# One core, Trainium2: a transformer block whose probabilities are split and whose results are summed by GpSimd, with the scaling on ScalarE

## The chip, the cores and the metric

The kernel runs on one core of one Trainium2 chip. The metric is the device time of one execution in microseconds (us). The kernel before took 1066.15 us, the median of three runs (1060.33 to 1068.78). The engines are TensorE (PE, with its weight loads as PEld), VectorE (DVE), ScalarE (ACT), GpSimd (POOL) and SyncE (SP), whose queue issues the DMAs.

## The reference, cut to what matters

The block has two halves with a layer norm ahead of each. The change touches the first, causal attention over 2 batches of 1024 tokens, 16 heads of 128:

```
q, k, v = h @ W_Q + b_Q, h @ W_K + b_K, h @ W_V + b_V       # per head
scores  = q @ k.T / sqrt(128), masked to the lower triangle
attn    = softmax(scores)
z       = attn @ v
out     = sum over heads of z @ W_O, + b_O
x       = x + ga * out
...     # layer norm, then 8 small experts, the best 2 per token
```

## The kernel before, in words

Every float32 product is made of three matmuls on a high part and a low part of each operand. So each matrix that goes into TensorE is split: one engine writes the rounded "hi", and another computes "lo", the value minus hi.

The attention works in 8 **pairs** of heads. A pair has 4 **units** (u = 0 to 3: batch 0 with head 0 and 1, batch 1 with head 0 and 1). Even units are u = 0 and 2, odd ones 1 and 3. A unit has 8 **steps**, q = 0 to 7, one for each tile of 128 queries. Tile q has (q+1) x 128 scores in a row, so its operations grow from 128 to 1024 columns. Pairs 1 to 6 are one loop; the first and last are written out.

No scheduler moves anything. Each engine walks the same list of steps in its own program order (`pair` and `schedule`), and semaphores tie the engines together. At step q, with t its running number:

- **TensorE** computes the scores of tile t+2 (`score`; there are two score buffers, so it waits until the exponential of tile t is done), and then the step's *pieces* from the tables `PIECES_EVEN` and `PIECES_ODD`. A "proj" piece projects q or k of the next unit, "v" the values, "wo" multiplies finished z by W_O. These go through two alternating banks, `p_bank`, and each waits until the piece before the last has been read out (`bank_free`, `LEFT`). "z 1" and "z 0" multiply the transposed probabilities by the values for the queries 512 to 1023 of the unit before, and 0 to 511 of this one.
- **VectorE** (L1046 to L1112): the masked maximum of tile t+2 (`maximum`), the reciprocal of the row sum of tile t+1 (`invert`), the lo parts of the step's pieces (`lo_projection`, `lo_values`, `lo_z`) or, for "wo", the sum into `acc` (`add_projected`, L1096), then `half_lo` of tile t (L1104: probabilities x 32768 / row sum, minus the hi half), and last `scale_inverse` of tile t+1 (L1064: 32768 / row sum).
- **ScalarE**: the exponential of tile t+1 (`exponential`, L946), then the hi parts of the pieces, read from PSUM (L955, L960, L972). "Take" below means such a read-out of a bank by ScalarE.
- **GpSimd**: `half_hi` of tile t+1 (L681: scale and round to float16), and at q = 0 of units 1, 2 and 3 the split of the next weights (L692, L694).
- **SyncE** sends both halves of tile t through two transposing DMAs into `pT`, which "z" reads. There are 4 slots of probabilities and of halves; `exponential` of tile t+1 waits until the halves of tile t-3 are made.

After the last pair come the second layer norm and the experts, which the change does not touch.

Of the kernel before, what the change touches and what calls it, by code (L numbers as in the profile page):

```python
# [5 lines left out]
P = 128  # L6
# [31 lines left out]
PIECES_EVEN = [(0, "wo", 0), (1, "wo", 1), (2, "proj", 0), (3, "z", 1), (4, "proj", 1), (5, "z", 0),  # L38
               (6, "wo", 2), (6, "proj", 2), (7, "proj", 3), (7, "wo", 3)]
PIECES_ODD = [(0, "v", 0), (1, "v", 1), (2, "proj", 0), (3, "z", 1), (4, "proj", 1), (5, "z", 0),  # L40
# [8 lines left out]
PIECES_END = [(2, "h2", 0), (3, "z", 1), (3, "h2", 1), (5, "z", 0), (5, "router", 0),  # L49
# [421 lines left out]
def attend(nc, sb, sem, g):  # L471
# [11 lines left out]
    with ExitStack() as scope:  # L483
# [3 lines left out]
        def split(name, shape):  # L487
# [12 lines left out]
        b_o = sbl("b_o", [P, DM])  # L500
        z = [split(f"z{i}", [P, SEQ]) for i in range(2)]
# [71 lines left out]
        LEFT = {"proj": S["proj_lo"], "v": S["v_lo"], "wo": S["wo_added"],  # L573
# [18 lines left out]
        def schedule(first, last):  # L592
# [30 lines left out]
        with nc.Block() as block:  # L623
# [50 lines left out]
            def _(pool):  # L674
                pool_spare = (S["mask_ready"], [pool.alloc_register(f"pool_until_{n}") for n in range(2)])
                def half_hi(i, u, q):
# [25 lines left out]
                def pair(i, first, last):  # L702
                    for u, q, _, _, more in schedule(first, last):
                        if (u, q) == (1, 0):

                            wait_apart(pool, pool_spare, (S["raw_o_in"], 16 * (i + 1)), (S["wo_psum"], wo_to(i - 1, 1, 3)))
                            split_weights(raw_o, w_o_all(), wsplit_to(i, 0))
                        if (u, q) == (2, 0) and not last:

                            wait_apart(pool, pool_spare, (S["raw_qkv_in"], 16 * (i + 1)), (S["v_psum"], v_to(i, 1, 3)))  # L710
                            split_weights(raw_qkv[:, 2, :], w_of(2), wsplit_to(i, 1))
                        if (u, q) == (3, 0) and not last:
                            for kind in range(2):
# [3 lines left out]
                        if more:  # L717
                            half_hi(*after(i, u, q, 1))
                        if first and u == 1 and q in (2, 3, 4, 5):
                            set_acc(q - 2)  # L720
                        if last:
                            towards_experts(u, q)
# [36 lines left out]
                half_hi(0, 0, 0)  # L759
# [8 lines left out]
            def _(pe):  # L768
# [113 lines left out]
                def pair(i, first, last):  # L882
                    for u, q, pieces, ahead, _ in schedule(first, last):
# [48 lines left out]
                for k in range(2, 4):  # L932
                    pe.wait_ge(S["wo_added"], wo_to(PAIRS - 1, 1, k - 2))
# [4 lines left out]
            def _(act):  # L938
# [35 lines left out]

                def hi_h1(bank, i, u, n):
# [18 lines left out]
                TAKE = {"proj": hi_projection, "v": hi_values, "z": hi_z, "h1": hi_h1, "h2": hi_h2}  # L994

                def pair(i, first, last):
                    for u, q, pieces, _, more in schedule(first, last):
                        if more:
# [12 lines left out]
                        for n, what, k in pieces:  # L1011
                            if what in TAKE:
# [23 lines left out]
            def _(dve):  # L1036
# [55 lines left out]
                def add_projected(bank, i, b, k):  # L1092
# [4 lines left out]
                                           op0=ALU.mult, op1=ALU.add).then_inc(S["wo_added"], 1)  # L1097

                def half_lo(i, u, q):

                    s = q % SLOTS
                    wait(dve, S["half_hi"], tiles_to(i, u, q))
                    wait(dve, S["inv_scaled"], tiles_to(i, u, q))
                    v.scalar_tensor_tensor(out=halves[s][:, 1, 0:q + 1, :], in0=probs[s][:, 0:(q + 1) * P].rearrange("p (k n) -> p k n", n=P),  # L1104
                                           scalar=inv_scaled[:, s:s + 1], in1=halves[s][:, 0, 0:q + 1, :],
                                           op0=ALU.mult, op1=ALU.subtract).then_inc(S["half_lo"], 1)
# [90 lines left out]
                def pair(i, first, last):  # L1197
                    for u, q, pieces, ahead, more in schedule(first, last):
# [6 lines left out]
                        if first and (u, q) == (2, 0):  # L1205
                            dve.wait_ge(S["acc_set"], 4)
                        for n, what, k in pieces:
                            TAKE[what](bank_of(n, k), *target(i, u, what, k), k)
# [494 lines left out]
```

## Time and profile before

| | |
|---|---|
| median of three runs | 1066.15 us |
| the profiled execution, its own time | 1069.15 us |
| its span | 1067.2 us |
| PE busy | 947.8 us, 89% of the span |
| DVE busy | 859.8 us, 81% |
| ACT busy | 445.8 us, 42% |
| POOL busy | 352.1 us, 33% |

The span is the stretch from the first to the last instruction, and the time of the execution lies 1.95 us above it. Busy PE overstates the engine: matmuls overlap, and the record of each is longer than the distance to the next. In the timeline the distance between starts tells what a matmul occupies: 0.12 us for 256 columns and 0.23 for 512. PEclk 1.0 in a window is the clock of 2.4 GHz, 0.5 is 1.2 GHz.

The first exponential starts at 36.5 us and the last attention work is near 947 us, so attention has 85% of the span. The loop's pairs are regular: the pair shown below takes 109.3 us.

### The profile page before, as it was taken

Reading aid. Unit: us, or ns where it says so; the run is one execution under the profiler, and the core shown is the slowest. Engines: PE = TensorE matmul, PEld = TensorE weight load, DVE = VectorE, ACT = ScalarE, POOL = GpSimd, SP = SyncE. Lnnn points to the kernel's source line nnn. Section 1 sums busy time; section 2 is a strip of 40 time slices with the busy share of each in tenths; the row PEclk is TensorE's granted clock in tenths of the full one; section 3 lists DMA queues with packets and bytes.
Section 4 is the critical chain, followed back from the end, with each engine's and each line's share of the span. In section 5 each row is a group of like instructions: output and inputs, shape, how many; then the busy total and the mean of one; then the engine's idle time right before and its main releaser. Section 6 shows DMA issues by size and latency. Waiting matters only on the chain. (4 is left out here: it accounts for less than half of the span.)

```text
span 1067.2 us, 19818 instructions
## 1 busy us (share of the span) xinstructions
PE 947.8 (89%) x5441; PEld 757.5 (71%) x5441; DVE 859.8 (81%) x2494; ACT 445.8 (42%) x893; POOL 352.1 (33%) x407
## 2 busy tenths in 40 slices
PE   5899998998999899989999899989998887888997
PEld 5767776776777677767777677767776675767886
DVE  7689888887888778877888788878888879677566
ACT  2454444444444444443444344434444342433432
POOL 2143422241323232322332232323241325235534
PEclk9899999999999999999999999999999998798999
DMA  4255455555444554445444444444447534420001
GB/s 168 56 93 89 87 125 87 90 90 127 91 88 87 122 95 89 88 91 116 90 89 89 110 97 86 90 111 92 88 89 138 121 70 80 81 74 1 21 21 40
DMA packets 322105, 94.84 MB, mean 89 GB/s; under 512 B 312432, under 2 KB 318704, under 8 KB 321904
## 3 DMA queue, kind: packets, MB, share of 16 engines
q1 hardware_dynamic: 322032, 94.08, 42.9%
q14 instruction: 54, 0.44, 0.1%
q8 instruction: 19, 0.31, 0.1%
HBM read 16.42 MB, written 2.10 MB: 17 GB/s over the span
## 5 line engine op out<-in xcount | busy, mean ns | idle before, releaser
L681 POOL TENSOR_SCALAR halves<-probs,inv_sum 128x128 f16<-128x128 f32 (+7 forms) x256 | 194.8, 761 | 607.7 <-DVE inv_sum L1059 593.3
L946 ACT ACTIVATE probs<-s_tile,neg_max 128x128 f32<-128x128 f32 (+7 forms) x256 | 189.1, 739 | 119.6 <-DVE neg_max L1053 116.1
L1104 DVE SCALAR_TENSOR_TENSOR halves<-probs,inv_scaled,halves 128x128 f16<-128x128 f32 (+7 forms) x256 | 229.5, 897 | 0.3
L773 PE MATMUL s_tile<-k_hi,q_hi 128*128 128x512 f32 (+3 forms) x384 | 140.0, 365 | 30.4 <-ACT probs L946 30.3
L773 PE MATMUL z_bank<-pT,v_hi 128*128 128x512 f16 (+3 forms) x384 | 127.3, 331 | 39.6 <-DMA pT<-halves 39.6
L1049 DVE TENSOR_REDUCE m_rest<-s_tile 128x1 f32<-128x128 f32 (+6 forms) x224 | 153.4, 685 | 0.0
L774 PE MATMUL s_tile<-k_lo,q_hi 128*128 128x512 f32 (+3 forms) x384 | 135.2, 352 | 0.0
L775 PE MATMUL s_tile<-k_hi,q_lo 128*128 128x512 f32 (+3 forms) x384 | 134.9, 351 | 0.0
L773 PE MATMUL p_bank<-h_hi,w_qkv_hi 128*128 128x512 f32 x256 | 108.8, 425 | 21.0 <-DVE acc L1096 8.4
L774 PE MATMUL z_bank<-pT,v_hi 128*128 128x512 f16 (+3 forms) x384 | 126.8, 330 | 0.0
L1112 DVE SCALAR_TENSOR_TENSOR z_lo<-z_bank,biases,z_hi 128x512 fp32r<-128x512 f32 x64 | 48.0, 750 | 96.3 <-ACT z_hi L972 96.3
L972 ACT ACTIVATE z_hi<-z_bank,biases 128x512 fp32r<-128x512 f32 x64 | 44.1, 689 | 194.3 <-issue 145.6
L775 PE MATMUL z_bank<-pT,v_lo 128*128 128x512 f16 (+3 forms) x384 | 123.4, 330 | 0.0
L773 PEld LDWEIGHTS s_tile<-k_hi,q_hi 128*128 128x128 f32 x384 | 74.4, 194 | 47.6 <-ACT probs L946 37.9
L774 PE MATMUL p_bank<-h_lo,w_qkv_hi 128*128 128x512 f32 x256 | 103.7, 405 | 0.0
L775 PE MATMUL p_bank<-h_hi,w_qkv_lo 128*128 128x512 f32 x256 | 103.3, 404 | 0.0
L773 PEld LDWEIGHTS z_bank<-pT,v_hi 128*128 128x128 f16 x384 | 37.8, 98 | 82.2 <-issue 53.8
L1046 DVE CUSTOM_DVE_ANT_0 s_tile<-s_tile,mask 128x128 f32<-128x128 f32 x256 | 73.9, 289 | 9.8 <-issue 9.6
L774 PEld LDWEIGHTS s_tile<-k_lo,q_hi 128*128 128x128 f32 x384 | 74.5, 194 | 9.7
L775 PEld LDWEIGHTS s_tile<-k_hi,q_lo 128*128 128x128 f32 x384 | 74.2, 193 | 8.4
L773 PE MATMUL p_bank<-w_o_hi,z_hi 128*128 128x256 f32 x256 | 75.7, 296 | 2.4 <-DVE z_lo L1112 1.7
L955 ACT ACTIVATE q_hi<-p_bank,biases 128x512 fp32r<-128x512 f32 x64 | 44.1, 689 | 79.5 <-issue 56.9
(225 smaller groups left out, 2174.8 us busy)
## 6 DMA issues: line engine op xcount, KB each, us to landing
pT<-halves SPq DMA_TRANSPOSE x512, 2.6
raw<-in_wqkv SPq DMA_DIRECT2D x7, 768.0 KB, 5.3
raw<-in_wo SPq DMA_DIRECT2D x8, 256.0 KB, 3.1
out<-acc SPq DMA_DIRECT2D x3, 512.0 KB, 3.0
acc<-in_x SPq DMA_DIRECT2D x2, 512.0 KB, 5.0
wm<-in_wmod SPq DMA_DIRECT2D x1, 1024.0 KB, 8.9
acc<-in_x SPq DMA_DIRECT2D x1, 1024.0 KB, 11.2
x_first<-in_x SPq DMA_DIRECT2D x1, 1024.0 KB, 7.6
```

What stands on the lines that cost most here:

```text
L681: pool.tensor_scalar(halves[s][:, 0, 0:q + 1, :], probs[s][:, 0:(q + 1) * P].rearrange("p (k n) -> p k n", n=P), inv_sum[:, s:s + 1], P_SC ...
L773: mm(dst, a[0], b[0], start=start, stop=False)
L774: mm(dst, a[0], b[1], start=False, stop=False)
L775: return mm(dst, a[1], b[0], start=False, stop=stop)
L946: nc.scalar.activation(probs[s][:, 0:w], s_tiles[q % 2][:, 0:w], ACT.Exp, bias=neg_max[:, s:s + 1], scale=SCALE, accum_out=row_sum[:, s:s ...
L955: nc.scalar.activation(dst[0][:, :], bank[:, :], ACT.Identity, bias=bias_of(kind, i, u % 2)).then_inc(S["proj_hi"], 1)
L972: nc.scalar.activation(z[head][0][:, c * HALF:(c + 1) * HALF], bank[:, :], ACT.Identity, bias=bias_of(2, i, head)).then_inc(S["z_hi"], 1)
L1046: v.tensor_tensor_reduce(out=diag, in0=diag, in1=mask[:, :], scale=1.0, scalar=-3e38, op0=ALU.add, op1=ALU.max, accum_out=m_diag[:, s:s + ...
L1049: v.tensor_reduce(out=m_rest[:, s:s + 1], in_=t[:, 0:q * P], axis=AX.X, op=ALU.max).then_inc(S["partial_max"], 1)
L1104: v.scalar_tensor_tensor(out=halves[s][:, 1, 0:q + 1, :], in0=probs[s][:, 0:(q + 1) * P].rearrange("p (k n) -> p k n", n=P), scalar=inv_sc ...
L1112: v.scalar_tensor_tensor(out=lo, in0=bank[:, :], scalar=bias_of(2, i, head), in1=hi.bitcast(F32), op0=ALU.add, op1=ALU.subtract).then_inc( ...
```

## The change

ScalarE scales the probabilities in place (`normalise`: x 32768 / row sum, from the reciprocal of `scale_inverse`) as the first thing of each step, ahead of the next exponential. GpSimd then rounds tile t to float16 and subtracts (`halve`: a copy and a tensor_tensor), at step t where `half_hi` stood at step t-1. VectorE's `half_lo` is gone. Each "wo" result is now scaled and read from PSUM by ScalarE into one of two new buffers (`take_projected`), and GpSimd adds it into `acc` one step later; only those of the very last unit stay on VectorE. In the tables, "z 1" moves from step 3 to step 4 and "proj 1" from 4 to 3. Every engine but TensorE handles a "z" piece one step after TensorE makes it (`late`).

```diff
-PIECES_EVEN = [(0, "wo", 0), (1, "wo", 1), (2, "proj", 0), (3, "z", 1), (4, "proj", 1), (5, "z", 0),
+PIECES_EVEN = [(0, "wo", 0), (1, "wo", 1), (2, "proj", 0), (3, "proj", 1), (4, "z", 1), (5, "z", 0),
...
-        LEFT = {"proj": S["proj_lo"], "v": S["v_lo"], "wo": S["wo_added"],
+        LEFT = {"proj": S["proj_lo"], "v": S["v_lo"], "wo": S["wo_out"],
...
-                    pieces = [(n, what, k) for n, (at, what, k) in pieces_of(first, last, u) if at == q]
+                    pieces = [(n, what, k) for n, (at, what, k) in pieces_of(first, last, u) if at + (late and what == "z") == q]
...
# GpSimd
-                    wait_apart(pool, pool_spare, (S["inv_ready"], tiles_to(i, u, q)), (landed[s], n))
-                    pool.tensor_scalar(halves[s][:, 0, 0:q + 1, :], probs[s][:, 0:(q + 1) * P].rearrange("p (k n) -> p k n", n=P),
-                                       inv_sum[:, s:s + 1], P_SCALE, ALU.mult, ALU.mult).then_inc(S["half_hi"], 1)
+                    wait_apart(pool, pool_spare, (S["normed"], tiles_to(i, u, q)), (landed[s], n))
+                    pool.tensor_copy(halves[s][:, 0, 0:q + 1, :], wide).then_inc(S["half_hi"], 1)
+                    wait(pool, S["half_hi"], tiles_to(i, u, q))
+                    pool.tensor_tensor(halves[s][:, 1, 0:q + 1, :], wide, halves[s][:, 0, 0:q + 1, :],
+                                       ALU.subtract).then_inc(S["half_lo"], 1)
+                def add_projected(i, b, k):
...
+                    wait(pool, S["wo_out"], wo_to(i, b, k))
+                    pool.tensor_tensor(dst, dst, projected[k % 2][:, :], ALU.add).then_inc(S["wo_added"], 1)
...
# ScalarE
+                def normalise(i, u, q):
+                    s = q % SLOTS
+                    w = (q + 1) * P
+                    wait(act, S["inv_scaled"], tiles_to(i, u, q))
+                    nc.scalar.activation(probs[s][:, 0:w], probs[s][:, 0:w], ACT.Copy,
+                                         scale=inv_scaled[:, s:s + 1]).then_inc(S["normed"], 1)
+                def take_projected(bank, i, b, k):
+                    wait_apart(act, act_spare, (S["wo_psum"], wo_to(i, b, k)), (S["wo_added"], wo_to(i, b, k) - 2))
+                    nc.scalar.activation(projected[k % 2][:, :], bank[:, :], ACT.Copy,
+                                         scale=v_back[:, bass.ds(i, 1)]).then_inc(S["wo_out"], 1)
...
                     for u, q, pieces, _, more in schedule(first, last):
+                        normalise(i, u, q)
                         if more:
                             exponential(*after(i, u, q, 1))
...
# VectorE
-                        half_lo(i, u, q)
```

ScalarE's order in unit 1 of the first pair, steps 2 to 5, before. `probs,row_sum<-s_tile` is an exponential, `q_hi`, `k_0_hi` and `z_hi` are takes:

```order
L946 ACTIVATE probs,row_sum<-s_tile,neg_max 128x512
L955 ACTIVATE q_hi<-p_bank,biases 128x512
L946 ACTIVATE probs,row_sum<-s_tile,neg_max 128x640
L972 ACTIVATE z_hi<-z_bank,biases 128x512
L946 ACTIVATE probs,row_sum<-s_tile,neg_max 128x768
L955 ACTIVATE k_0_hi<-p_bank,biases 128x512
L946 ACTIVATE probs,row_sum<-s_tile,neg_max 128x896
L972 ACTIVATE z_hi<-z_bank,biases 128x512
```

The same four steps now; `probs<-probs,inv_scaled` is `normalise`:

```order
L995 ACTIVATE probs<-probs,inv_scaled 128x384
L962 ACTIVATE probs,row_sum<-s_tile,neg_max 128x512
L971 ACTIVATE q_hi<-p_bank,biases 128x512
L995 ACTIVATE probs<-probs,inv_scaled 128x512
L962 ACTIVATE probs,row_sum<-s_tile,neg_max 128x640
L971 ACTIVATE k_0_hi<-p_bank,biases 128x512
L995 ACTIVATE probs<-probs,inv_scaled 128x640
L962 ACTIVATE probs,row_sum<-s_tile,neg_max 128x768
L995 ACTIVATE probs<-probs,inv_scaled 128x768
L962 ACTIVATE probs,row_sum<-s_tile,neg_max 128x896
L988 ACTIVATE z_hi<-z_bank,biases 128x512
```

A scaling stands ahead of each exponential, and the first `z_hi` has moved from step 3 to step 5 (the second, from 5 to 6, is just past these rows).

VectorE's order over the end of step 2 and step 3 of the same unit, before, from the lo part of a projection on:

```order
L1083 SCALAR_TENSOR_TENSOR q_lo<-p_bank,biases,q_hi 128x512
L1104 SCALAR_TENSOR_TENSOR halves<-probs,inv_scaled,halves 128x384
L1064 TENSOR_SCALAR inv_scaled<-inv_sum 128x1
L1046 ISA s_tile,m_diag<-s_tile,mask 128x128
L1046 ISA m_diag 128x1
L1049 TENSOR_REDUCE m_rest<-s_tile 128x1
L1053 TENSOR_SCALAR neg_max<-m_diag,m_rest 128x1
L1059 RECIPROCAL inv_sum<-row_sum 128x1
L1112 SCALAR_TENSOR_TENSOR z_lo<-z_bank,biases,z_hi 128x512
L1104 SCALAR_TENSOR_TENSOR halves<-probs,inv_scaled,halves 128x512
L1064 TENSOR_SCALAR inv_scaled<-inv_sum 128x1
```

The end of step 3 in that unit now, and steps 4 and 5:

```order
L1112 SCALAR_TENSOR_TENSOR k_0_lo<-p_bank,biases,k_0_hi 128x512
L1093 TENSOR_SCALAR inv_scaled<-inv_sum 128x1
L1075 ISA s_tile,m_diag<-s_tile,mask 128x128
L1075 ISA m_diag 128x1
L1078 TENSOR_REDUCE m_rest<-s_tile 128x1
L1082 TENSOR_SCALAR neg_max<-m_diag,m_rest 128x1
L1088 RECIPROCAL inv_sum<-row_sum 128x1
L1093 TENSOR_SCALAR inv_scaled<-inv_sum 128x1
L1075 ISA s_tile,m_diag<-s_tile,mask 128x128
L1075 ISA m_diag 128x1
L1078 TENSOR_REDUCE m_rest<-s_tile 128x1
L1082 TENSOR_SCALAR neg_max<-m_diag,m_rest 128x1
```

The `halves` rows are gone, and `inv_scaled`, which `normalise` waits for, still stands behind the lo part of the step's pieces.

## Rows read from the trace of the kernel before

**Rows 1.** The page, sections 1 and 2: busy time, and the span in 40 slices.

```profile
PE 947.8 (89%) x5441; PEld 757.5 (71%) x5441; DVE 859.8 (81%) x2494; ACT 445.8 (42%) x893; POOL 352.1 (33%) x407
```

**Rows 2.** Windows: pair 4's units, pair 5. Length; busy PE, PEld, DVE, ACT, POOL; PEclk.

```profile
471.00:501.10 30.10, 26.33 (x144) 20.56 (x144) 21.93 (x65) 11.01 (x25) 5.85 (x9) 0.94 0.50 114
501.10:526.80 25.70, 24.29 (x144) 19.29 (x144) 21.82 (x66) 12.35 (x27) 8.84 (x11) 1.00 0.47 92
526.80:553.90 27.10, 24.84 (x147) 19.62 (x147) 23.67 (x72) 11.56 (x26) 8.12 (x11) 1.00 0.45 89
553.90:580.40 26.50, 24.65 (x145) 19.30 (x145) 22.87 (x65) 12.40 (x27) 10.65 (x13) 1.00 0.45 89
580.40:689.70 109.30, 100.04 (x579) 78.68 (x579) 90.27 (x266) 47.26 (x99) 33.41 (x41) 0.98 0.47 96
```

**Rows 3.** Waits of PE in pairs 4 and 5: total us, times, longest us.

```profile
PE z_bank L773 <- DMA pT<-halves: 8.3, 8, 1.3
PE s_tile L773 <- ACT probs L946: 7.1, 6, 2.1
```

**Rows 4.** Timeline of VectorE: start us, duration us, instruction [idle before].

```profile
588.15 0.30 DVE L1046 CUSTOM_DVE_ANT_0 s_tile<-s_tile,mask 128x128 f32<-128x128 f32 x1 [1.90 <-issue]
...
653.23 0.75 DVE L1112 SCALAR_TENSOR_TENSOR z_lo<-z_bank,biases,z_hi 128x512 fp32r<-128x512 f32 x1 [1.20 <-ACT z_hi L972]
653.89 0.74 DVE L1104 SCALAR_TENSOR_TENSOR halves<-probs,inv_scaled,halves 128x512 f16<-128x512 f32 x1
654.55 0.15 DVE L1064 TENSOR_SCALAR inv_scaled<-inv_sum 128x1 f32<-128x1 f32 x1
```

**Rows 5.** Timeline of PE: start of z 1, of the score after it.

```profile
674.63 0.39 PE L773 MATMUL z_bank<-pT,v_hi 128*128 128x512 f16 x1
678.84 0.48 PE L773 MATMUL s_tile<-k_hi,q_hi 128*128 128x512 f32 x1
```

**Rows 6.** Timeline of PE and ACT: a bank's last matmul, its take, the next.

```profile
525.68 0.39 PE L775 MATMUL p_bank<-h_hi,w_qkv_lo 128*128 128x512 f32 x1
526.17 0.69 ACT L955 ACTIVATE k_hi<-p_bank,biases 128x512 fp32r<-128x512 f32 x1 [0.70 <-PE p_bank L775]
526.76 0.36 ACT L946 ACTIVATE probs<-s_tile,neg_max 128x128 f32<-128x128 f32 x1
```

**Rows 7.** Groups by shape, ACT: busy us, mean ns of one | idle before.

```profile
L946 ACT ACTIVATE probs<-s_tile,neg_max 128x1024 f32<-128x1024 f32 x32 | 35.5, 1110 | 1.3 <-DVE neg_max L1053 1.3
...
L1416 ACT ACTIVATE up_hi<-p_bank 128x512 fp32r<-128x512 f32 x32 | 19.0, 596 | 51.8 <-PE p_bank L1469 51.8
...
L1407 ACT ACTIVATE w_a_hi<-raw 128x1024 fp32r<-128x1024 f32 x1 | 1.1, 1056 | 0.0
...
L1407 ACT ACTIVATE w_a_hi<-raw 128x512 fp32r<-128x512 f32 x1 | 0.6, 622 | 0.0
```

**Rows 8.** POOL: the page's group of `half_hi`, then groups by shape.

```profile
L681 POOL TENSOR_SCALAR halves<-probs,inv_sum 128x128 f16<-128x128 f32 (+7 forms) x256 | 194.8, 761 | 607.7 <-DVE inv_sum L1059 593.3
...
L694 POOL TENSOR_TENSOR w_qkv_lo<-raw,w_qkv_hi 128x512 fp32r<-128x512 f32 x21 | 27.0, 1286 | 1.7
L694 POOL TENSOR_TENSOR w_o_lo<-raw,w_o_hi 128x512 fp32r<-128x512 f32 x8 | 17.1, 2140 | 0.7
...
L1367 POOL TENSOR_TENSOR acc<-acc,res 128x1024 f32<-128x1024 f32 x3 | 7.2, 2401 | 0.2
...
L692 POOL CAST w_o_hi<-raw 128x512 fp32r<-128x512 f32 x8 | 4.9, 612 | 2.5 <-PE p_bank L775 2.2
```

**Rows 9.** DVE: `half_lo`'s group on the page, and two lines' durations (ns min/median/max).

```profile
L1104 DVE SCALAR_TENSOR_TENSOR halves<-probs,inv_scaled,halves 128x128 f16<-128x128 f32 (+7 forms) x256 | 229.5, 897 | 0.3
L1053 DVE TENSOR_SCALAR neg_max<-m_diag,m_rest x224: 212/214/218, 36.9 to 917.6; 128x1 f32<-128x1 f32 x112
L1064 DVE TENSOR_SCALAR inv_scaled<-inv_sum x256: 139/147/154, 37.2 to 925.8; 128x1 f32<-128x1 f32 x128
```

**Rows 10.** The page, section 6: issues of the transposing DMA, us to landing.

```profile
pT<-halves SPq DMA_TRANSPOSE x512, 2.6
```

More of the change, by code:

```diff
@@ L500, in attend @@
         b_o = sbl("b_o", [P, DM])
+        projected = [sbl(f"projected{n}", [P, 2 * DM]) for n in range(2)]
         z = [split(f"z{i}", [P, SEQ]) for i in range(2)]
@@ L590, in bank_free, with schedule @@
             wait(eng, LEFT[what], COUNT[what](*target(bi, bu, what, k), k))
-        def schedule(first, last):
+        def schedule(first, last, late=True):
             for u in range(UNITS):
                 for q in range(QT):
-                    pieces = [(n, what, k) for n, (at, what, k) in pieces_of(first, last, u) if at == q]
+                    pieces = [(n, what, k) for n, (at, what, k) in pieces_of(first, last, u) if at + (late and what == "z") == q]
                     left = QT * (UNITS - u) - q - 1 if last else QT
@@ L716, in pair @@
                                 split_weights(raw_qkv[:, kind, :], w_of(kind), wsplit_to(i, 2 + kind))
-                        if more:
-                            half_hi(*after(i, u, q, 1))
+                        halve(i, u, q)
                         if first and u == 1 and q in (2, 3, 4, 5):
                             set_acc(q - 2)
+                        for k, at in enumerate(WO_AT):
+                            if (u, q) in ((2, at + 1), (3, at - QT + 1)):
+                                add_projected(i, 0, k)
+                            if not first and (u, q) in ((0, at + 1), (1, at - QT + 1)):
+                                add_projected(i - 1, 1, k)
                         if last:
@@ L758, in _ @@
                                    base=0, pattern=[[-1, P]], channel_multiplier=1).then_inc(S["mask_ready"], 1)
-                half_hi(0, 0, 0)
                 pair(0, True, False)
@@ L882, in pair @@
                 def pair(i, first, last):
-                    for u, q, pieces, ahead, _ in schedule(first, last):
+                    for u, q, pieces, ahead, _ in schedule(first, last, late=False):
                         if ahead:
@@ L932, in _ @@
                 for k in range(2, 4):
[L933 removed]
+                    pe.wait_ge(S["wo_last"], k - 1)
                     out_project(p_bank[(k + 1) % 2], PAIRS - 1, 1, k)
@@ L1011, in pair @@
                         for n, what, k in pieces:
-                            if what in TAKE:
+                            if what in TAKE and not (what == "wo" and last and u == UNITS - 1):
                                 TAKE[what](bank_of(n, k), *target(i, u, what, k), k)
@@ L1096, in add_projected @@
                     v.scalar_tensor_tensor(out=dst, in0=bank[:, :], scalar=v_back[:, bass.ds(i, 1)], in1=dst,
[L1097 to L1106, printed above, removed]
+                                           op0=ALU.mult, op1=ALU.add).then_inc(S["wo_last"], 1)
                 def lo_z(bank, i, u, c):
@@ L1204, in pair @@
                             dve.wait_ge(S["h1_lo"], NORM1_BANKS - EARLY)
-                        if first and (u, q) == (2, 0):
-                            dve.wait_ge(S["acc_set"], 4)
                         for n, what, k in pieces:
-                            TAKE[what](bank_of(n, k), *target(i, u, what, k), k)
+                            if what != "wo" or last and u == UNITS - 1:
+                                TAKE[what](bank_of(n, k), *target(i, u, what, k), k)
                         if not last and (u, q) == NORMS_AT:
                             bound(i)
-                        half_lo(i, u, q)
                         if more:
```

17 lines of the change are left out of this document (11 added, 6 removed).

## The prediction, on record before the changed kernel ran

> **What bounds the kernel now.** I read the page first [rows 1]: PE is busy 89% of the span and DVE 81%, so the average names two suspects. The second view is busy time by stretch [rows 2]: the reader is to see that the loop repeats (109.3 us a pair; units of 30.1, 25.7, 27.1 and 26.5 us) and that DVE works 21.8 to 23.7 us of every unit. PE's busy figure hides slack. By the distances between matmuls (0.46 ns a column: 0.12 us for 256), a unit's matmuls are 36 x 0.175 us for scores, 8 pieces of 1.40, z 1 of 4.2 [rows 5] and z 0 of 1.6 (3,840 columns to z 1's 9,984): 23.3 us. A unit lasts 27.3 on average. PE has 4.0 us of slack in a unit, 16 us in a pair; that is what a change elsewhere could win at most.
>
> The third view is what PE waits for [rows 3]: in two pairs 8.3 us on transposed halves and 7.1 us on exponentials. Both lie behind DVE: the exponential of a tile waits for its maximum, and the landing waits for `half_lo`. So today's cycle runs through DVE, where `half_lo` alone holds 229.5 us [rows 9].
>
> **The change, part by part.**
>
> *Removed from DVE.* `half_lo` (256 x 0.897 us) and 60 of the 64 sums into `acc` (0.73 us each). DVE falls from about 22.6 to 14 us a unit: no longer a bound. Nothing is credited for this by itself; what counts is the next latest path, below.
>
> *Added on ScalarE.* 256 scalings. No row shows float32 in place with a scale from memory. Plain copies from SBUF took 622 ns at 512 columns and 1056 at 1024 [rows 7]; a take with a bias from memory took 0.69 us against 596 ns without [rows 6, 7], so I add 0.09: about 0.38 us at 128 columns rising by 0.11 a tile to 1.15 at 1024. Bounds: without the 0.09, and the exponential's 0.36 to 1.11 plus 0.09. The "wo" takes add 60 x 0.69 us. ScalarE's next instruction starts 0.59 us after a take of 0.69 [rows 6], so I count spacings. ScalarE's load becomes some 5.4 (scalings) + 5.9 (exponentials) + 5.9 (ten takes) = 17.2 us a unit: busy, not full.
>
> *On GpSimd.* For each unit, 8 casts, priced as `half_hi`'s mean of 0.761 us (sum 6.1; the cast of 512 columns at 612 ns says a little less) and subtractions at 1.286 for 512 and 2.40 for 1024 columns [rows 8], so 0.17 + 2.18 ns a column: sum 11.4. A pair is 4 x 17.5 + 8 sums of 1.29 + 4 weight splits of 1.90 = 88 us, with gaps about 93. Under today's 109.3, and I walked its queue: in unit 3, behind two splits and a sum, tile 3's halves end 3 us before z 0 asks for them. The landing of a transposing DMA, 2.6 us [rows 10], just fits in. So it lags and recovers, hidden by the four slots and by z 1 moved a step later. Cost nothing while it stays under about 110 us a pair; the w_o rate (2140 ns for 512 [rows 8]) on all subtractions would make it 88 + 46 + 5 = 139.
>
> That slow rate needs a word. The w_o splits ran beside `half_lo`. After the change `half_lo` is gone, so I take 1286. The Trainium skill (SBUF — State Buffer, "Who interferes with whom") says a VectorE instruction with two SBUF inputs locks GpSimd's reads out for its whole length, and that VectorE's tensor_scalar can enter modes that do so too. By the second half, the tiny `neg_max` and `inv_scaled` could now wait behind GpSimd's long subtractions; the trace shows 212 to 218 and 139 to 154 ns for them, never more [rows 9], so I give this rule no time.
>
> *The new wait, which decides.* ScalarE's scaling of tile t stands ahead of the exponential of t+1 and waits for `inv_scaled` of t. On DVE this stands behind the lo part of step t-1's last piece, which waits for ScalarE's take of that piece. So each step with a piece is now serial: scaling, exponential, takes on ScalarE, then the lo part (0.66 us until `inv_scaled` starts, 0.15 more [rows 4]: 0.02 for the semaphore included, 0.86), and again. Before, ScalarE never waited for `inv_scaled`.
>
> I walk one unit, from the last matmul of z 1 (time 0), even to odd unit. Score 7 to 1.40; 0.26 until its reader starts (525.68 + 0.23 to 526.17 [rows 6]); maximum of 1024 columns 1.45, reciprocal 0.07, lo of z 1 0.66, `inv_scaled` 0.15: scaling of tile 6 starts at 4.0. It spaces 0.94, exponential 7 1.11, three takes 1.88, lo and `inv_scaled` 0.86: scaling 7 at 8.8. Then 1.05 + 0.36, two takes with the first one's lo done meanwhile: scaling 0 at 11.8 (13.0 behind an odd unit, where v 3 has a lo part). TensorE's piece 0 could start only at 11.7, when its bank's lo part was done, so its take is at 13.4: scaling 1 at 15.0. Then 0.39 + 0.58 + take 0.69 + 0.86: scaling 2 at 17.5; 0.50 + 0.69 + 0.69 + 0.86: scaling 3 at 20.3; 0.61 + exponential 4 with its accumulator read 0.90: 21.8. Score 6 takes 1.2, z 1 4.2: 27.3 us. Odd to even comes to 27.1 (no lo parts for "wo", but the 13.0).
>
> A pair: 4 x 27.2 = 108.8; plus 1.7 for `bound` on DVE in unit 2, which stands ahead of `inv_scaled`; plus 3.5 kept for unit 0 (30.1 against 26.5 today: DVE stood still for 1.90 us at 588.15 with nothing to wait for [rows 4], then PE's clock fell: 0.94 in that unit [rows 2]); plus 0.9 for one more low-clock stretch of that kind a pair, half of what unit 0 shows. Sum 114.9, that is +5.6 a pair and for 8 pairs **+45 us**. Prologue, experts and the end: 0 (a "wo" sum or two later on GpSimd, under 1 us).
>
> 1069.15 + 45 = 1114 us for the profiled execution. The median of the runs lies 3 us under the profiled one before, so I predict **1111 us**.
>
> **The rivals.**
>
> *A: faster, because the cycle is shorter than I walked.* For it: DVE loses 8.6 us of work in each unit, and today's waits [rows 3] all lie behind DVE. If scaling t finds `inv_scaled` ready (the lo parts finish while ScalarE is busy elsewhere), the scalings come off the path: about 4.6 us a unit, and PE's 23.3 plus small waits, some 24.6, sets the pace: 4 x 24.6 + 1.7 + 3.5 = 103.6 a pair, -46, 1020 us. It decides once the walk is under 25.8 a unit. Against: program order puts the lo part ahead of `inv_scaled` in seven of eight steps.
>
> *B: no change.* The walk is 1.4 us too long in each unit; 1066 us.
>
> *C: GpSimd is the bound.* The subtraction with a float16 operand has no row. At 2140 ns for 512 columns a pair takes 139 us: +240, 1305 us. It decides above 1.4 times my rate. The Trainium skill (GPSIMD Engine Reference, "Engine selection") speaks against the change just here: two-input elementwise work belongs on VectorE. By its 2.6 cycles an element at 1.2 GHz the subtraction of 1024 columns would be 2.2 us without overhead, an estimate from that page; the trace's 2.40 agrees, and then it stays hidden.
>
> *D: the clock.* PE would be idle 14% of each unit in gaps of 0.4 to 0.8 us. If those cost it the clock for long stretches, as in unit 0, scores and pieces on the path stretch: +3 us a unit, +95, 1160 us. Against: gaps of 0.6 to 1.3 us in units 1 to 3 left it at 1.00 [rows 2, 3].
>
> **How the numbers follow.** My walk 0.56, D 0.09, C 0.05, B 0.12, A 0.18. Own range of the walk: 1 us a unit either way, 1080 to 1145. To hold 8 in 10 the range takes in B, the nearer half of A and D: **1045 to 1165**. Faster or slower begins at 1%, about what a measurement of this kernel can tell: faster 0.19, same 0.13, slower 0.68.
>
> **What would show it.** Right: ScalarE's scaling idle behind `inv_scaled` in most steps, DVE's busy share near 52%, ACT's near 62%, POOL's near 72%, PE waiting for exponentials and for bank read-outs, z no longer waiting for landings, units of 27 to 29 us. Wrong: scalings without idle time before them and units under 26 us (A); GpSimd without gaps and exponentials or z waiting for halves (C); PEclk under 0.9 in the loop (D).

## The result, and the profile after the change

The changed kernel takes **1140.83 us**, the median of four runs (1138.34 to 1141.54); the kernel before took 1067.47 us in four runs beside it (1060.33 to 1069.52). The ratio is 1.070 [1.064, 1.075]: slower. The forecast was 1111 us in a range of 1045 to 1165, so the direction held and 30 of the 73 us were missing from it.

The page of the changed kernel, busy time of each engine (compare [rows 1]), then the costliest group of ScalarE and two of GpSimd (busy us, mean ns of one | idle before them):

```profile
PE 976.4 (86%) x5441; PEld 753.4 (66%) x5441; DVE 658.5 (58%) x2178; ACT 646.4 (57%) x1209; POOL 709.9 (62%) x723
...
L995 ACT ACTIVATE probs<-probs,inv_scaled 128x128 f32<-128x128 f32 (+7 forms) x256 | 198.4, 775 | 299.5 <-DVE inv_scaled L1093 299.5
L683 POOL CAST halves<-probs 128x128 f16<-128x128 f32 (+7 forms) x256 | 170.1, 665 | 310.6 <-ACT probs L995 286.8
L685 POOL TENSOR_TENSOR halves<-probs,halves 128x128 f16<-128x128 f32 (+7 forms) x256 | 329.2, 1286 | 20.5
```

No engine is full: VectorE's busy time fell by 201 us, and PE's share from 89 to 86%. Two idle times stand out: ScalarE stood for 299.5 us ahead of its scalings, each time for `inv_scaled`, and GpSimd for 286.8 us behind those scalings.

The waits of the changed kernel over its whole span (engine, what it was to write, line; the work waited for: total us, times, longest us), answering to [rows 3]:

```profile
ACT probs L995 <- DVE inv_scaled L1093: 299.5, 229, 8.5
...
DVE s_tile L1075 <- PE s_tile L791: 152.4, 82, 5.3
...
PE s_tile L789 <- ACT probs L962: 72.4, 73, 2.5
DVE q_lo L1112 <- ACT q_hi L971: 51.5, 64, 3.1
...
PE p_bank L789 <- POOL w_qkv_lo L707: 6.5, 7, 1.1
```

Read together they are a ring: ScalarE waits for VectorE, VectorE for ScalarE's takes and for scores, and PE for exponentials. One turn of its inner part, between ScalarE and VectorE, in the timelines of ScalarE, VectorE and ScalarE again (start us, duration us [idle before]), unit 1 of pair 4:

```profile
554.49 0.69 ACT L971 ACTIVATE q_hi<-p_bank,biases 128x512 fp32r<-128x512 f32 x1 [0.18 <-issue]
...
555.33 0.75 DVE L1112 SCALAR_TENSOR_TENSOR q_lo<-p_bank,biases,q_hi 128x512 fp32r<-128x512 f32 x1 [0.81 <-ACT q_hi L971]
555.99 0.14 DVE L1093 TENSOR_SCALAR inv_scaled<-inv_sum 128x1 f32<-128x1 f32 x1
...
556.17 0.72 ACT L995 ACTIVATE probs<-probs,inv_scaled 128x512 f32<-128x512 f32 x1 [0.99 <-DVE inv_scaled L1093]
```

The take starts at 554.49 and the next scaling at 556.17, 1.68 us later: the take's own 0.69, 0.15 to the lo part, 0.66 until `inv_scaled` starts, 0.18 until the scaling does. That scaling needs nothing of `q_hi`; it waits only because `inv_scaled` stands behind `q_lo` on VectorE.

Windows of the changed kernel: the four units of pair 4, each from its first exponential to that of the next unit (answering to [rows 2]), then the first pair, the six loop pairs, and all behind them. Length; busy PE, PEld, DVE, ACT, POOL; PEclk, DMA share, GB/s:

```profile
513.40:545.10 31.70, 27.64 (x153) 21.15 (x152) 15.13 (x54) 18.06 (x36) 18.02 (x18) 0.95 0.47 107
545.10:573.50 28.40, 24.75 (x141) 18.34 (x140) 16.19 (x56) 18.06 (x36) 19.71 (x20) 1.00 0.43 86
573.50:604.30 30.80, 27.40 (x154) 20.94 (x154) 16.61 (x60) 18.56 (x36) 19.77 (x20) 0.94 0.38 75
604.30:633.60 29.30, 24.71 (x141) 18.54 (x140) 16.25 (x56) 18.09 (x36) 21.51 (x22) 1.00 0.42 82
...
36.50:158.00 121.50, 102.69 (x547) 76.85 (x546) 73.11 (x252) 76.50 (x143) 74.87 (x78) 0.94 0.40 74
158.00:871.50 713.50, 621.20 (x3467) 468.13 (x3466) 385.12 (x1356) 436.31 (x824) 474.17 (x480) 0.98 0.43 89
871.50:1139.20 267.70, 227.39 (x1317) 185.93 (x1316) 176.76 (x490) 120.37 (x226) 152.18 (x149) 0.91 0.31 63
```

The same stretches before took 107.3, 655.2 and 268.2 us. So the span's +72.0 us is +14.2 in the first pair, +58.3 in the loop (118.9 us a pair against 109.2) and -0.5 behind it. The last pair is in the third stretch: VectorE had the layer norm's extra work there, and its busy time fell from 200.9 to 176.8 us; what paid for the ring in this stretch is taken up further down.

### The profile page after: what moved, and what is told of

The parts are those of the page before. It is cut to its first block and busy times, and to the rows that moved or that the text cites. A ratio compares the mean times of both kernels' runs of the same rounds, so it can differ in the third digit from the quotient of the medians.

```text
span 1139.2 us, 20027 instructions
## 1 busy us (share of the span) xinstructions
PE 976.4 (86%) x5441; PEld 753.4 (66%) x5441; DVE 658.5 (58%) x2178; ACT 646.4 (57%) x1209; POOL 709.9 (62%) x723
## 5 line engine op out<-in xcount | busy, mean ns | idle before, releaser
L995 ACT ACTIVATE probs<-probs,inv_scaled 128x128 f32<-128x128 f32 (+7 forms) x256 | 198.4, 775 | 299.5 <-DVE inv_scaled L1093 299.5
L683 POOL CAST halves<-probs 128x128 f16<-128x128 f32 (+7 forms) x256 | 170.1, 665 | 310.6 <-ACT probs L995 286.8
L685 POOL TENSOR_TENSOR halves<-probs,halves 128x128 f16<-128x128 f32 (+7 forms) x256 | 329.2, 1286 | 20.5
L789 PE MATMUL s_tile<-k_hi,q_hi 128*128 128x512 f32 (+3 forms) x384 | 150.5, 392 | 73.0 <-ACT probs L962 72.4
L962 ACT ACTIVATE probs<-s_tile,neg_max 128x128 f32<-128x128 f32 (+7 forms) x256 | 185.1, 723 | 1.3 <-DVE neg_max L1082 1.3
L791 PE MATMUL s_tile<-k_hi,q_lo 128*128 128x512 f32 (+3 forms) x384 | 137.2, 357 | 0.0
L789 PE MATMUL z_bank<-pT,v_hi 128*128 128x512 f16 (+3 forms) x384 | 129.8, 338 | 7.0 <-DMA pT<-halves 6.2
L790 PE MATMUL z_bank<-pT,v_hi 128*128 128x512 f16 (+3 forms) x384 | 128.4, 334 | 0.0
L1088 DVE RECIPROCAL inv_sum<-row_sum 128x1 f32<-128x1 f32 x256 | 41.2, 161 | 100.2 <-ACT probs L962 96.6
L789 PE MATMUL p_bank<-w_qkv_hi,h_hi 128*128 128x256 f32 x256 | 74.6, 291 | 8.5 <-DVE q_lo L1112 8.0
L1112 DVE SCALAR_TENSOR_TENSOR q_lo<-p_bank,biases,q_hi 128x512 fp32r<-128x512 f32 x64 | 48.1, 751 | 51.5 <-ACT q_hi L971 51.5
## 6 DMA issues: line engine op xcount, KB each, us to landing
acc<-in_x SPq DMA_DIRECT2D x1, 1024.0 KB, 11.3
```

Source lines behind the costliest of these rows:

```text
L683: pool.tensor_copy(halves[s][:, 0, 0:q + 1, :], wide).then_inc(S["half_hi"], 1)
L685: pool.tensor_tensor(halves[s][:, 1, 0:q + 1, :], wide, halves[s][:, 0, 0:q + 1, :], ALU.subtract).then_inc(S["half_lo"], 1)
L789: mm(dst, a[0], b[0], start=start, stop=False)
L790: mm(dst, a[0], b[1], start=False, stop=False)
L791: return mm(dst, a[1], b[0], start=False, stop=stop)
L962: nc.scalar.activation(probs[s][:, 0:w], s_tiles[q % 2][:, 0:w], ACT.Exp, bias=neg_max[:, s:s + 1], scale=SCALE, accum_out=row_sum[:, s:s ...
```

## The experiments

Two theories stood at the start. **The ring**: `inv_scaled` comes too late, and the exponential stands behind the scaling that waits for it. **GpSimd**: its queue, with casts and subtractions added, is the bound (rival C), or holds back the landings. The expectations number them 1 and 2. Theory 3 there is that the later place of z 1 costs the time, and theory 4 that the moved "wo" results carry part of the loss. All ratios are against the kernel before, which ran beside each.

### Taking the ring apart

*`inv_scaled` early.* VectorE makes it right behind the reciprocal, ahead of the pieces' lo parts:

```diff
 invert(*after(i, u, q, 1))
+scale_inverse(*after(i, u, q, 1))
...
-if more:
-    scale_inverse(*after(i, u, q, 1))
```

> The changed kernel with one edit: VectorE computes inv_scaled of tile t+1 right behind its reciprocal, ahead of the lo parts of step t. Theory 1 (the cycle scaling, exponential, takes, lo part, inv_scaled sets the pace, since inv_scaled stands behind the lo part): ScalarE no longer waits for lo parts; the 299.5 us that it stood idle ahead of scalings fall under 100 us, a unit of 28.4 to 31 us becomes 24 to 26, and the time 980 to 1040 us, below the kernel before. Theory 2 (GpSimd's rate or its lag sets the pace: 79 us busy of 119 in a pair, casts and subtractions in series): the order on VectorE does not matter, 1120 to 1145 us. Theory 3 (z 1 moved to step 4 costs the time): also 1120 to 1145 us.

*Exponential first.* ScalarE's exponential of the next tile stands ahead of the scaling:

```diff
-normalise(i, u, q)
 if more:
     exponential(*after(i, u, q, 1))
+normalise(i, u, q)
```

> The changed kernel with one edit: ScalarE computes the exponential of tile t+1 ahead of the scaling of tile t, so the exponential no longer stands behind the wait for inv_scaled. Theory 1: the exponential (0.45 to 1.1 us) runs beside the lo part (0.9 us with inv_scaled), so 0.5 to 0.9 us fall away in seven of eight steps: -4 to -5 us a unit, 985 to 1040 us. Theories 2 (GpSimd's rate) and 3 (the place of z 1): 1120 us or more, or even slower, since the halves come later.

*Both edits:*

> Both edits together: inv_scaled early on VectorE, the exponential ahead of the scaling on ScalarE. Theory 1: either edit alone already opens the cycle, so the two add little to each other: within 20 us of the better one, 975 to 1030 us, with TensorE's own matmuls (23.3 us a unit) and GpSimd (93 us a pair with gaps) next in line. Theory 2: 1120 us or more.

Measured: early `inv_scaled` 1060.59 us, ratio 0.996 [0.992, 0.999]; exponential first 1082.97, 1.015 [1.009, 1.022]; both 1058.66, 0.991 [0.987, 0.995]. The first edit alone takes back all of the 73 us and a little more, the second 58 of them, and the same arithmetic runs on the same engines. The timeline of ScalarE with early `inv_scaled`:

```profile
506.15 0.69 ACT L971 ACTIVATE q_hi<-p_bank,biases 128x512 fp32r<-128x512 f32 x1 [0.50 <-issue]
506.74 0.71 ACT L995 ACTIVATE probs<-probs,inv_scaled 128x512 f32<-128x512 f32 x1
```

The scaling follows the take after 0.59 us, its spacing, where it took 1.68 before. With both edits the wait for `inv_scaled` has left the list, and that for landings has grown. The waits of three kernels, first early `inv_scaled`, then exponential first, then both:

```profile
ACT probs L995 <- DVE inv_scaled L1093: 143.8, 82, 7.8
...
PE z_bank L789 <- DMA pT<-halves: 19.1, 15, 3.3
```

```profile
ACT probs L995 <- DVE inv_scaled L1093: 55.6, 106, 2.1
```

```profile
ACT probs L962 <- DVE neg_max L1082: 129.6, 81, 7.8
...
PE z_bank L789 <- DMA pT<-halves: 36.2, 23, 4.2
...
PE p_bank L789 <- POOL w_qkv_lo L707: 16.0, 7, 2.3
PE s_tile L789 <- ACT probs L962: 15.8, 12, 2.4
```

In the first kernel 143.8 us of waiting for `inv_scaled` are left, where under 100 were expected. They are 82 waits of up to 7.8 us, and with both edits ScalarE has 81 waits of up to 7.8 us ahead of the exponential, for its maximum. So what is left is one stop under two names: ScalarE waits for the maximum of a tile whose score comes late. The kernel before had it too, with 116.1 us.

The ring is shown as the cause: two different edits that open it, one on each engine, each take the loss away or most of it. My hope of some 1000 us for the version without it was not met: it stopped at 1058. z now waits longer for landings, but whether these waits bound it is another question.

### GpSimd's work doubled in part

A second cast of each tile into a spare buffer, between the cast and the subtraction:

```diff
 pool.tensor_copy(halves[s][:, 0, 0:q + 1, :], wide).then_inc(S["half_hi"], 1)
+pool.tensor_copy(again..., wide).then_inc(S["extra"], 1)
+wait(pool, S["extra"], tiles_to(i, u, q))
```

> The changed kernel, and GpSimd makes each cast to float16 a second time into a spare buffer, between the cast and the subtraction: 256 more instructions of 0.67 us, 170 us of work, 21 us a pair, so its busy share goes from 62% to some 77%. Theory 1 (GpSimd is off the path apart from one wait for split weights in unit 3): within 15 us of the changed kernel, 1135 to 1160 us. Theory 2 (GpSimd sets the pace): nearly the whole 170 us shows, 1250 us or more.

Measured 1151.36 us, 1.079 [1.075, 1.083]; the page of this kernel:

```profile
PE 980.9 (85%) x5441; PEld 758.6 (66%) x5441; DVE 670.2 (58%) x2178; ACT 646.8 (56%) x1209; POOL 863.2 (75%) x979
```

GpSimd took 153 us more work, and the kernel 10.5 us more time. So 7% of the added work shows: GpSimd is nearly off the path of the changed kernel, and rival C falls.

### Parts of the change alone

*Only the tables and `late`*, in the kernel before (the lines of the tables and of `late` in the change's diff, and nothing else; odd units and the last pair alike):

```diff
-(2, "proj", 0), (3, "z", 1), (4, "proj", 1), (5, "z", 0)
+(2, "proj", 0), (3, "proj", 1), (4, "z", 1), (5, "z", 0)
```

> The kernel before with only the tables of the change (z 1 at step 4, proj 1 at step 3) and the read-out of z one step later on ScalarE, VectorE and GpSimd; half_lo and the wo sums stay on VectorE. Theory 1 (the pace of the changed kernel comes from the scaling ahead of the exponential): this part alone costs little, since VectorE with 22 to 24 us of work in a unit still sets the pace, and z 0 finds its halves landed: 1040 to 1070 us. Theory 3 (the place of z 1 and its later read-out cost the time): 1100 us or more.

Measured 1039.08 us, 0.974 [0.970, 0.979]: **faster than both kernels**, and the lowest time of this study. Its page, then two of its waits:

```profile
PE 941.6 (91%) x5441; PEld 744.9 (72%) x5441; DVE 870.4 (84%) x2494; ACT 448.7 (43%) x893; POOL 362.4 (35%) x407
```

```profile
PE s_tile L773 <- ACT probs L946: 29.9, 34, 2.6
PE z_bank L773 <- DMA pT<-halves: 8.6, 8, 3.5
```

Before, z's first matmuls waited 39.6 us for landings over the whole span; 31.0 of them are gone, and the kernel gained some 28. It was not z 1, which moved, that had waited: 37.8 of the 39.6 us lay ahead of z 0, which stayed at step 5. Timelines of VectorE and PE in the kernel before show how:

```profile
516.93 0.75 DVE L1112 SCALAR_TENSOR_TENSOR z_lo<-z_bank,biases,z_hi 128x512 fp32r<-128x512 f32 x1 [2.48 <-ACT z_hi L972]
517.60 0.74 DVE L1104 SCALAR_TENSOR_TENSOR halves<-probs,inv_scaled,halves 128x512 f16<-128x512 f32 x1
```

```profile
521.07 0.39 PE L773 MATMUL z_bank<-pT,v_hi 128*128 128x512 f16 x1 [0.91 <-DMA pT<-halves]
```

At step 3 the `half_lo` of tile 3 stood behind the lo part of z 1, for which VectorE waited 2.48 us. It ended at 518.34, and z 0 could start 2.73 us later, about the time to landing of 2.6 us [rows 10]. The waits of VectorE for `z_hi`, before and with the tables alone:

```profile
DVE z_lo L1112 <- ACT z_hi L972: 96.3, 62, 4.2
```

```profile
DVE z_lo L1112 <- ACT z_hi L972: 3.9, 1, 3.9
```

So the kernel before had the fault of the changed one in another place: work that TensorE needs soon stood behind a read-out that it does not depend on. The run does not tell the new place of z 1 and the later read-out apart.

*Everything but the tables*: the changed kernel with tables and `late` as before.

> The changed kernel with its tables and the later read-out of z undone (z 1 at step 3, proj 1 at step 4, read out in the same step); scaling, halves and wo sums stay moved. The tables alone gave the kernel before 27 us (1039.1). Theory 1 with parts that add: 1141 + 27 = 1168 us, 1150 to 1190. If the later read-out of z only helps while VectorE sets the pace, and costs nothing or something here: 1125 to 1150 us. The halves now come a step later than before, so z 1 at step 3 may also wait for them: then above 1190 us.

Measured 1140.52 us, 1.070 [1.065, 1.075], the same as the whole change. The parts don't add. The waits of this kernel say why:

```profile
PE z_bank L789 <- DMA pT<-halves: 8.4, 10, 2.8
```

VectorE again waits 102.5 us for `z_hi`, but no `half_lo` stands behind it now, and the landing is in time (8.4 us of waiting, not 39.6). So the tables are worth nothing there. I had expected the tables' gain to come back as a loss.

*Tables and the "wo" results moved, probabilities as before* (VectorE's `half_lo` back, no scaling on ScalarE):

```diff
-normalise(i, u, q)                       # ScalarE
-halve(i, u, q)                           # GpSimd
+half_hi(*after(i, u, q, 1))
+half_lo(i, u, q)                         # VectorE
```

> The changed kernel with half_hi and half_lo back as before the change (GpSimd rounds, VectorE scales and subtracts) and no scaling on ScalarE; the tables and the wo results on ScalarE and GpSimd stay. Theory 1: the 102 us between the tables alone (1039.1) and the changed kernel (1140.8) all belong to the scaling in front of the exponential, and the wo move by itself helps, since VectorE sets the pace there (84% busy) and loses 60 x 0.73 = 44 us: 1010 to 1040 us. Theory 4 (the wo takes on ScalarE or the sums on GpSimd carry part of the loss): above 1045 us.

Measured 1046.7 us, 0.979 [0.973, 0.984]. The way from before to after is then 1067 → 1039 (tables) → 1047 ("wo" moved; the intervals of the two overlap) → 1141 (scaling on ScalarE and both halves on GpSimd). The last part costs some 94 us, of which an early `inv_scaled` takes back 80. I had expected 1010 to 1040 us here, from 44 us less work on the engine that I took for the bound; VectorE's busy time did fall by 24 us, from 870.4 to 846.0, and nothing was gained. 1046.7 us is just past the 1045 from which the expectation speaks of a loss by the moved "wo" results, but the interval does not tell that from none.

*The "wo" results back on VectorE*, in the changed kernel, whole sums as before:

```diff
-LEFT = {..., "wo": S["wo_out"], ...}
+LEFT = {..., "wo": S["wo_last"], ...}
...
-if what in TAKE and not (what == "wo" and last and u == UNITS - 1):
+if what in TAKE and what != "wo":
```

> The changed kernel with the wo results read and summed by VectorE, as before the change; the scaling and the halves stay on ScalarE and GpSimd. Theory 1: in even units the step's last lo part comes back to the cycle (0.66 us in the four wo steps of a pair's unit 2 and 0, of which two stood behind a proj part anyway), and four takes of 0.59 us leave ScalarE: within 15 us of the changed kernel's 1140.8. Theory 2 (GpSimd's rate sets the pace): GpSimd loses 60 sums of 1.29 us, so 60 to 80 us faster, 1065 to 1080 us.

Measured 1134.94 us, 1.064 [1.060, 1.068]; barely told apart from the change. That part does not carry the result.

### The waits that the prediction left out, and the version without the ring

*The last two weight splits a step apart*, so that PE's first projection for the next pair waits for one and not for both:

```diff
-if (u, q) == (3, 0) and not last:
-    for kind in range(2):
+if u == 3 and q in (0, 1) and not last:
+    for kind in (q,):
```

> The changed kernel with one edit: the two weight splits that GpSimd makes at the start of unit 3 are taken apart (q at step 0, k at step 1) and each projection waits for its own. In the changed kernel unit 3 lasts 29.1 us from the end of z 1 to the end of the next, 0.9 more than unit 1, and TensorE waits there 0.9 to 1.1 us for the split weights. If that wait is on the path of the cycle: 1 us a pair, 6 to 9 us faster, 1132 to 1135 us. If the cycle through ScalarE and VectorE has the slack for it: within 3 us of 1140.8.

Measured 1132.34 us, 1.062 [1.056, 1.068]. The wait for split weights went from 6.5 us in all to 0.3; the median fell by 8.5, with intervals that overlap. With the ring taken apart, the same edit:

> The kernel with inv_scaled early and the exponential first (1058.7 us), and the last two weight splits on GpSimd taken apart: the one for q at step 0 of unit 3, the one for k at step 1, each waited for only by the projection that reads it. In the trace of that kernel TensorE waits 16.0 us in 7 pairs for the split weights. If that wait is on the path: 8 to 16 us faster, 1043 to 1051 us. If the halves, which come later behind the second split, take its place: no change, 1055 to 1062 us.

1059.64 us, 0.993 [0.991, 0.995]: nothing on the 1058.66 of "both". But here the edit did not remove the wait that it was meant for: 16.0 us in 7 waits became 11.3 us in 14. The waits for landings stayed at 35.4 us. So the run does not say what the split weights cost in this version.

*Both edits, and the "wo" results on VectorE*, to relieve GpSimd's queue:

> The kernel with inv_scaled early and the exponential first (1058.7 us), and the wo results read and summed by VectorE again. VectorE has room there (64% busy); GpSimd loses 83 us and ScalarE 41 us. In that kernel TensorE waits 36.2 us for landings and 16.0 us for split weights, both behind GpSimd's queue, whose halves come in bursts that SyncE then sends at 1.2 us each. If GpSimd's lag is the next path: 15 to 35 us faster, 1024 to 1044 us. If it is not: within 8 us of 1058.7.

1042.56 us, 0.978 [0.973, 0.983]: 0.013 below "both", so relief on GpSimd counts here, where it hardly did in the changed kernel. PE waits 5.5 us less for landings (30.7) and 8.6 less for split weights (7.4). Where the landings come from shows in "both", in the timelines of GpSimd and PE (start, duration) and in the records of SyncE's queue (first its timeline, then ns, min/median/max):

```profile
612.35 1.29 POOL L707 TENSOR_TENSOR w_o_lo<-raw,w_o_hi 128x512 fp32r<-128x512 f32 x1
613.58 0.29 POOL L683 CAST halves<-probs 128x128 f16<-128x128 f32 x1
...
618.82 1.16 POOL L685 TENSOR_TENSOR halves<-probs,halves 128x512 f16<-128x512 f32 x1
```

```profile
626.06 0.39 PE L789 MATMUL z_bank<-pT,v_hi 128*128 128x512 f16 x1 [2.03 <-DMA pT<-halves]
```

```profile
613.93 13.52 SPq L646 DMA_TRANSPOSE pT<-halves  x10
```

```profile
L646 SPq DMA_TRANSPOSE pT<-halves x512: 1106/1209/2515, 43.3 to 917.2; - x171
```

GpSimd, held up by a sum and a weight split, makes the halves of tiles 0 to 3 in one burst, from 613.6 to 620.0. SyncE's queue records 1.2 us for each transposing DMA, and their starts lie 1.3 to 1.4 us apart (ten in 13.52 us). The eighth starts at 623.43 and has landed at 625.83; z 0 starts at 626.06, after 2.03 us of waiting. At that spacing the 16 of a unit take about 22 us of its 26, so the queue itself has little slack. No run here makes it shorter.

*z 0 a step later as well* (step 6), in that version with the splits apart:

```diff
-(4, "z", 1), (5, "z", 0), (6, "wo", 2), (6, "proj", 2)
+(4, "z", 1), (6, "wo", 2), (6, "proj", 2), (6, "z", 0)   # odd units alike
```

> The kernel with inv_scaled early, the exponential first and the wo sums on VectorE (1042.6 us), with the two weight splits taken apart, and z 0 made at step 6, behind the projection, instead of step 5. In that kernel TensorE waits 30.7 us for landings ahead of z 0, since GpSimd delivers the halves late and SyncE takes 1.2 us for each of two transposes a tile. If these waits are on the path: 15 to 35 us faster, 1008 to 1028 us. If the chain from z 1 over score 7 and its maximum to the next exponentials sets the pace anyway: 1035 to 1048 us.

1041.2 us, 0.975 [0.971, 0.980]: no gain on 1042.56. The landings left the list, and this wait took their place:

```profile
PE p_bank L786 <- DVE z_lo L1129: 38.9, 16, 2.6
```

This is the other branch of the expectation: taking the landings away alone gains nothing. So landings are not shown to bound the version without the ring. The chain from z 1 over score 7 and its maximum to the next exponentials, which the expectation names, stays the likely bound (129.6 us of waiting for maxima in "both"), but no run here shortens it, and the z_lo wait took the landings' place.

Even with the ring open, no version with the probabilities' work moved is faster than the one that changes the tables alone (1039.08; the interval of this one overlaps it).

## Why the prediction was right, and by how much it was short

**The new wait: right.** The walk named the ring and its turn. In the timelines of pair 4, unit 0 to 1, the scalings start 4.22, 8.98, 11.93, 15.45, 17.97 and 21.11 us after the last matmul of z 1, and the next z 1 ends at 28.20; predicted were 4.0, 8.8, 11.8, 15.0, 17.5, 20.3 and 27.3. z 1 itself took 4.21 us (4.2). No rate was wrong by much. From one end of z 1 to the next, the four units of pair 4 took 31.8, 28.2, 31.1 and 29.1 us, together 120.2 as in the windows, 5.3 more than the 114.9 of the sum, and this is where they lie:

| term, us a pair | predicted | measured, pair 4 | short by |
|---|---|---|---|
| the walk, units 1 to 3 | 27.1 to 27.3 each | 28.2 in unit 1 | 0.9 + 0.9 + 0.7 |
| `bound` in unit 2 | 1.7 | 2.1 (583.67 to 585.74) | 0.4 |
| a second stretch at lower clock | 0.9 | unit 2, PEclk 0.94; 1.0 is what its 31.1 leaves beside the other rows | 0.1 |
| PE waits for split weights in unit 3 | 0 | 0.9, and 0.2 at the next | 1.1 |
| unit 0's stall | 3.5 | 4.7 (31.8 - 27.1) | 1.2 |

**The walk is a mis-sized term of the loop**: behind by 0.1 to 0.2 us up to scaling 0, by 0.9 at the end of the unit. Two steps, from scaling 0 to 1 and from scaling 2 to 3, took 0.3 us more than walked each and carry most of it. With the stall of unit 0 and the waits for split weights it makes up nearly all of the 5.3. The loop's mean, 118.9 us, is 4.0 over the sum, 24 us in six pairs.

**Unit 0's stall: 3.5 kept, more came.** VectorE again stood still with nothing to wait for, at the loop's turn, and now `inv_scaled` and the scaling stand right behind it. Timelines of VectorE and ScalarE:

```profile
519.49 0.30 DVE L1075 CUSTOM_DVE_ANT_0 s_tile<-s_tile,mask 128x128 f32<-128x128 f32 x1 [3.11 <-issue]
...
520.66 0.51 ACT L995 ACTIVATE probs<-probs,inv_scaled 128x256 f32<-128x256 f32 x1 [2.74 <-DVE inv_scaled L1093]
```

In [rows 4] the same stop was 1.90 us. In the three kernels that keep `half_lo` on VectorE (before, tables alone, "wo" moved) this stop lasts 1.9 to 2.1 us, in the others 2.5 to 3.3, whether the ring is open or not. Why it grew stays open.

**Weight splits: missed.** I priced GpSimd's queue at nothing while it stayed under 110 us a pair. In unit 3 PE did wait for it, once a pair:

```profile
612.88 0.51 PE L789 MATMUL p_bank<-h_hi,w_qkv_hi 128*128 128x512 f32 x1 [0.90 <-POOL w_qkv_lo L707]
```

The run with the splits apart took this wait away, and 8.5 us with it as far as its interval tells. An average load under the limit did not keep each result in time.

**The pairs outside the loop.** I counted 5.6 us for each of eight pairs. The six in the loop cost 9.7 each, the first 14.2 (its unit 0 took 34.5 us, 28.5 before; why it costs more was not tried), the last close to nothing. But the ring is not free there. From the first exponential of the last pair to the end the single traces show 268.2 us before, 260.8 with the tables alone, 267.7 with the whole change and 259.1 with `inv_scaled` early. So the ring costs some 8 us in this stretch too, and it is the rest of the change that wins as much; the tables alone win 7.4 there, so it need not be VectorE's relief. My flat 5.6 for each pair was 8.6 us too little in the first and 24.7 in the loop, and some 6 too much in the last stretch; that they cancel in part is luck.

**Prices.** ScalarE's scalings were right: 402 ns at 128 columns and 1152 at 1024 (0.38 and 1.15). GpSimd was cheaper than priced: casts 665 ns (761), the subtraction of 1024 columns 2142 ns (2400), and the w_o split 1269 ns (2140 in [rows 8]), with no `half_lo` beside it; the last section shows that pair. The groups by shape of GpSimd and ScalarE:

```profile
L685 POOL TENSOR_TENSOR halves<-probs,halves 128x1024 f16<-128x1024 f32 x32 | 68.5, 2142 | 2.6
...
L707 POOL TENSOR_TENSOR w_o_lo<-raw,w_o_hi 128x512 fp32r<-128x512 f32 x8 | 10.1, 1269 | 0.6
...
L995 ACT ACTIVATE probs<-probs,inv_scaled 128x1024 f32<-128x1024 f32 x32 | 36.9, 1152 | 30.9 <-DVE inv_scaled L1093 30.9
L995 ACT ACTIVATE probs<-probs,inv_scaled 128x128 f32<-128x128 f32 x32 | 12.9, 402 | 18.7 <-DVE inv_scaled L1093 18.7
```

So GpSimd was busy 62% of the span (72 predicted), and ACT 57% (62) in the longer span. VectorE came to 58%, not 52 to 53. Its records together are 259 us shorter (1026.2 to 767.1 us), near the 273 of the prices. But busy time counts once where two records overlap, and this overlap fell too, from 166 to 109 us, so the busy time fell by 201 only. PE's busy time rose by 28.6 us with the same 5441 matmuls: 18.2 of it are longer records (1820.8 to 1839.0 us), the rest is less overlap. With the measured 2142 ns the estimate from the Trainium skill (GPSIMD Engine Reference, "Elementwise — side-by-side cycle accounting"), 2.2 us, is the closer one. The advice against two-input work on GpSimd, which the prediction cites, does not explain the loss: with the ring open the subtractions are still there, and the time is 1060.59 us.

**The rivals.** *A* did not come about: ScalarE waited for `inv_scaled` ahead of 229 of its 256 scalings. Nor would its price have held: with the ring open the kernel stops at 1058 us, not 1020, for reasons that the runs above leave open. *B* falls with the ratio. *C* falls with the second cast; its price was also added up wrongly. At 2140 ns for 512 columns the 46 us of subtractions in a pair become 76, not 92, so a pair would take some 123 us and the kernel some 1180, not 139 and 1305. *D* falls: PEclk in the loop is 0.98, which pair 5 had before as well [rows 2]. The landings behaved as the walk had it: z waits 6.2 us for them in place of 39.6.

## What to carry to other kernels

When work moves between in-order engines, walk one turn of the ring that the new order forms, and look for a tiny producer that stands behind work it doesn't need: a 0.15 us instruction placed behind another's read-out cost 80 us here, with no engine over 62% apart from PE. Measure the parts of a bundled change alone: the tables alone won 2.6%, which the rest of the change hid. An engine's average load says little of when its results come; ask which result of its queue the slowest reader asks for first.

## What the runs showed of the hardware

**A one-column VectorE instruction waits for GpSimd.** The line of `bound_values` that multiplies two small SBUF operands, before and after (ns min/median/max), and the instance in pair 4 with what ran on GpSimd beside it:

```profile
L256 DVE SCALAR_TENSOR_TENSOR size_of<-size_of,h_bound x8: 219/219/219, 21.2 to 758.1; 128x1 f32<-128x1 f32 x8
```

```profile
L256 DVE SCALAR_TENSOR_TENSOR size_of<-size_of,h_bound x8: 219/576/640, 21.3 to 823.3; 128x1 f32<-128x1 f32 x8
...
L1093 DVE TENSOR_SCALAR inv_scaled<-inv_sum x256: 140/144/156, 37.3 to 996.1; 128x1 f32<-128x1 f32 x128
...
583.39 1.29 POOL L693 TENSOR_TENSOR acc<-acc,projected 128x512 f32<-128x512 f32 x1
584.12 0.57 DVE L256 SCALAR_TENSOR_TENSOR size_of<-size_of,h_bound 128x1 f32<-128x1 f32 x1
```

It ended at 584.69, as GpSimd's sum did at 584.68; it is one link of `bound` in unit 2, and 0.35 of the 0.4 us that `bound` took beyond its price. Two other runs bear this out. With the "wo" sums off GpSimd it took 219 to 221 ns again; with `inv_scaled` early, where it started 0.2 to 0.4 us into a sum, 946 to 1116 ns. The Trainium skill (SBUF — State Buffer, "Who interferes with whom") has two-input VectorE instructions and GpSimd's reads excluding each other; this trace agrees, down to one column. The one-column tensor_scalar, which I had weighed in the prediction, never took over 156 ns beside much more work on GpSimd.

**With wide operands the one that starts second waits.** In pair 4 of the kernel before, `half_lo` of 1024 columns started at 505.04 and GpSimd's w_o split at 505.19: `half_lo` took 1.27 us and the split 2.28. With the tables alone the split started first, at 490.63, and `half_lo` at 490.68: now the split took 1.29 us and `half_lo` 2.32. Which of the two starts first decides which engine loses the microsecond.

**Each transposing DMA holds SyncE's queue for 1.2 us** (median of 512; 1.3 to 1.4 from start to start in a burst), so a burst of ready halves lands late though the DMA engines are mostly idle: in "both" their share was 0.31 from 612 to 626 us, the stretch of the burst above.
